# Causal attention of a transformer block in one slot per pair of heads instead of two steps

## The diff under test

Each pair of heads is one slot in place of two steps. In a slot TensorE makes the scores of tiles 1 and 2, turns the first head (all three chunks), makes the scores of tiles 0 and 3, turns the second head, makes all of the values of the pair before (in one part, not two), then the items of the slot, the projection, and the transposes of a row's norm where there are any. The other engines' lists follow that order. The score tiles 0 and 1 now use banks 0 and 1 and tiles 2 and 3 banks 2 and 3; the items share those four banks; each of the three chunks of a head's transposes has a bank (4, 5, 6), and the values use bank 4. The work that belongs to a row (gate, residual, moments, norm) moves to slots 2 to 5. The amount of computation is the same.

```diff
     ITEMS = [
-        [("k", 2, 0), ("v", 3, 0)],
-        [("q", 3, 0)],
-        [("k", 3, 0)],
-        [("q", 4, 0), ("v", 4, 0)],
-        [("k", 4, 0)],
-        [("q", 5, 0), ("v", 5, 0)],
-        [("k", 5, 0)],
-        [("q", 6, 0), ("v", 6, 0)],
-        [("k", 6, 0), ("v", 7, 0)],
-        [("q", 7, 0), ("h2", 0, -1)],
-        [("k", 7, 0), ("h", 0, 1)],
-        [("q", 0, 1)],
-        [("k", 0, 1), ("v", 0, 1)],
-        [("q", 1, 1), ("v", 1, 1)],
-        [("k", 1, 1)],
-        [("q", 2, 1), ("v", 2, 1)],
+        [("q", 2, 0), ("k", 2, 0), ("v", 3, 0)],
+        [("q", 3, 0), ("k", 3, 0), ("v", 4, 0)],
+        [("q", 4, 0), ("k", 4, 0), ("v", 5, 0)],
+        [("q", 5, 0), ("k", 5, 0), ("v", 6, 0)],
+        [("q", 6, 0), ("k", 6, 0), ("v", 7, 0)],
+        [("q", 7, 0), ("k", 7, 0)],
+        [("q", 0, 1), ("k", 0, 1), ("v", 0, 1), ("v", 1, 1)],
+        [("q", 1, 1), ("k", 1, 1), ("v", 2, 1)],
     ]
     ORDER = {
-        "pe": (
-            [("scores", 0), ("turn", 0), ("turn", 1), ("items", 0), ("scores", 1), ("turn", 2), ("items", 1),
-             ("values", 0), ("project", 0)],
-            [("scores", 0), ("turn", 0), ("turn", 1), ("items", 0), ("turn", 2), ("scores", 1), ("items", 1),
-             ("values", 0)],
-        ),
-        "act": (
-            [("turn", 0), ("scores", 0), ("items", 0), ("items", 1), ("scores", 1)],
-            [("turn", 0), ("scores", 0), ("scores", 1), ("items", 0), ("values", 0), ("items", 1)],
-        ),
-        "dve": (
-            [("scores", 0), ("turn", 1), ("items", 0), ("inverse", 0), ("scores", 1), ("items", 1), ("turn", 2)],
-            [("scores", 0), ("turn", 1), ("items", 0), ("inverse", 0), ("scores", 1), ("items", 1), ("turn", 2)],
-        ),
+        "pe": [("scores", 1), ("scores", 2), ("turn", 0), ("turn", 1), ("turn", 2), ("scores", 0), ("scores", 3),
+               ("turn", 3), ("turn", 4), ("turn", 5), ("values", 0), ("items", 0), ("project", 0), ("rows", 0)],
+        "act": [("scores", 1), ("turn", 0), ("scores", 2), ("turn", 3), ("scores", 0), ("scores", 3), ("values", 0),
+                ("items", 0)],
+        "dve": [("rows", 0), ("scores", 1), ("scores", 2), ("turn", 1), ("turn", 2), ("rows", 1), ("scores", 0),
+                ("inverse", 0), ("scores", 3), ("turn", 4), ("turn", 5), ("inverse", 1), ("items", 0), ("rows", 2)],
+        "pool": [("split", 0), ("inverse", 0), ("rows", 0), ("inverse", 1)],
     }
-    ACT_ITEMS = ("q", "v")
-    TILE_ORDER = ((0, 3), (1, 2))
-    AT = {
-        "project6": 0, "project7": 2, "gate": 3, "add": 4, "moments2": 4,
-        "root2": 7, "normal2": 7, "moments1": 6, "root1": 7, "normal1": 8,
-    }
-    FLAT = [(step, item) for step in range(H) for item in ITEMS[step]]
-    assert len(FLAT) % 2 == 0
-    H_STEP = next(step for step, item in FLAT if item[0] == "h")
+    TILE_ORDER = (1, 2, 0, 3)
+    H_SLOT = 6
...
-        def bank_of(n):
-            return ps[n % 2]
...
+        def items(b, s):
+            return [(kind, index, b + rel) for kind, index, rel in ITEMS[s] if there(b + rel)]
+        def bank_of(kind, index):
+            return {"q": 0, "k": 1, "v": 3 if index == 1 else 2, "h": 3, "h2": 3}[kind]
+        def scored(b, s):
+            return (b, s + 1) if s + 1 < PAIRS else (b + 1, 0)
+        def weighted(b, s):
+            return (b, s - 1) if s else (b - 1, PAIRS - 1)
+        def projected(b, s):
+            return (b, s - 2) if s >= 2 else (b - 1, PAIRS + s - 2)
...
-            def scores(b, pair, i):
-                if i == TILE_ORDER[1][0]:
-                    for kind in ("q", "k"):
-                        after(pe, act_item[kind] if kind in ACT_ITEMS else dve_item[kind], nth(kind, pair, b))
-                after(pe, dve_min, tile_count(b, pair, i, 0))
+            def scores(b, s, i):
+                row, pair = scored(b, s)
+                if i == 1:
+                    after(pe, act_item["q"], nth("q", pair, row))
+                    after(pe, dve_item["k"], nth("k", pair, row))
+                if i == 2:
+                    late = [index + rel * 2 * TILES for kind, index, rel in ITEMS[s - 1] if kind == "v"]
+                    if late:
+                        after(pe, act_item["v"], nth("v", late[-1], b - 1 if s == 0 else b))
+                    if s == 5:
+                        after(pe, dve_item["h2"], b)
+                    if s == 6 and there(b + 1):
+                        after(pe, dve_item["h"], b + 2)
+                if i in (0, 3):
+                    after(pe, dve_min, tile_count(row, pair, i, 0) - 2)
                 tok, keys = slice(i * P, (i + 1) * P), slice(0, (i + 1) * P)
                 for h in range(2):
                     half = slice(DH * h, DH * (h + 1))
-                    nc.tensor.matmul(ps[2 + h][:, keys], q_sb[pair % 2][half, tok], k_sb[pair % 2][half, keys],
+                    nc.tensor.matmul(ps[2 * (i // 2) + h][:, keys], q_sb[pair % 2][half, tok], k_sb[pair % 2][half, keys],
                                      start=True, stop=True).then_inc(pe_s, 1)
-            def values(b, pair, part):
-                if part == 0:
-                    if pair % (PAIRS // 2) == 0:
-                        after(pe, act_item["v"], nth("v", TILES * (pair * 2 // PAIRS) + TILES - 1, b))
-                    after(pe, act_pt, (b * PAIRS + pair) * 2 + 2)
-                    after(pe, act_att, b * PAIRS + pair)
+            def values(b, s):
+                row, pair = weighted(b, s)
+                if pair % (PAIRS // 2) == 0:
+                    after(pe, act_item["v"], nth("v", TILES * (pair * 2 // PAIRS) + TILES - 1, row))
+                if there(b):
+                    after(pe, act_pt, b * H + 2 * s + 2)
                 else:
-                    after(pe, dve_pt, (b * PAIRS + pair) * 4 + 4)
-                for j in ((0,) if part == 0 else (1, 2, 3)):
+                    after(pe, act_att, row * PAIRS + pair)
+                after(pe, dve_pt, (row * PAIRS + pair) * 4 + 4)
+                for j in range(TILES):
                     for h in range(2):
                         head = pair * 2 + h
                         v = slice(head % (H // 2) * DH, (head % (H // 2) + 1) * DH)
-                        last = nc.tensor.matmul(ps[6][h * DH:(h + 1) * DH, j * P:S], v_sb[head * 2 // H][:, j, v],
+                        last = nc.tensor.matmul(ps[4][h * DH:(h + 1) * DH, j * P:S], v_sb[head * 2 // H][:, j, v],
                                                 pt[head % 4][:, PT_OFF[j]:PT_OFF[j] + S - j * P],
-                                                start=(j == 0), stop=(j == 3))
-                if part == 1:
-                    last.then_inc(pe_pv, 1)
+                                                start=(j == 0), stop=(j == TILES - 1))
+                last.then_inc(pe_pv, 1)
             def turn(b, u, c):
-                if c == 0:
+                if u % 2 == 0 and c == 0:
                     after(pe, pool_prob, (b * PAIRS + u // 2) * 2 + 2)
-                if c == 2:
-                    after(pe, act_pt, b * H + u + 1)
+                    after(pe, act_att, b * PAIRS + u // 2 - 1)
+                elif c == 0:
+                    after(pe, act_pt, b * H + u)
                 else:
-                    after(pe, dve_pt, (b * H + u) * 2 + c - 1)
-                bank = ps[4 + (u * 3 + c) % 2]
+                    after(pe, dve_pt, (b * H + u - 1) * 2 + c)
                 for z, (i, j) in enumerate(CHUNKS[c][0]):
                     col = P_OFF[i] + j * P
-                    last = nc.tensor.transpose(bank[:, z * P:(z + 1) * P], prob[:, u % 4, col:col + P], ident[:, :])
+                    last = nc.tensor.transpose(ps[4 + c][:, z * P:(z + 1) * P], prob[:, u % 4, col:col + P], ident[:, :])
                 last.then_inc(pe_t, 1)
...
+            def step(b, s):
+                for part, i in ORDER["pe"]:
+                    if part == "scores" and there(scored(b, s)[0]):
+                        scores(b, s, i)
                     if part == "turn" and there(b):
-                        turn(b, u, i)
-                    if part == "values" and there(weighted(b, u)[0]):
-                        values(*weighted(b, u), u % 2)
+                        turn(b, 2 * s + i // 3, i % 3)
+                        if s == 2 and i == 2 and there(b - 1):
+                            turn_gated(b - 1)
+                    if part == "values" and there(weighted(b, s)[0]):
+                        values(b, s)
                     if part == "items":
-                        for what in (todo[1:] if i else todo[:1]):
-                            item(b, *what)
-                    if part == "project":
-                        if u == AT["project6"] and there(b - 1):
-                            project(b - 1, PAIRS - 2)
-                        if u == AT["project7"] and there(b - 1):
-                            project(b - 1, PAIRS - 1)
```

(217 more changed lines are left out.)

111 lines of the change are left out of this document (38 added, 73 removed).

## The computation

```python
h = _layernorm(x, axis=-1) * (1 + ca) + sa
# attention
q = jnp.einsum('bpm,hmd->bphd', x, Q_w) + Q_b
k = jnp.einsum('bpm,hmd->bphd', x, K_w) + K_b
v = jnp.einsum('bpm,hmd->bphd', x, V_w) + V_b
logits = jnp.einsum('bqhd,bkhd->bhqk', q, k) / math.sqrt(D_HEAD)
logits = jnp.where(causal, NEG_MASK, logits)
scores = jax.nn.softmax(logits, axis=-1)
attn = jnp.einsum('bhqk,bkhd->bqhd', scores, v)
attn = jnp.einsum('bqhd,hdm->bqm', attn, O_w) + O_b
x = x + ga * attn
h = _layernorm(x, axis=-1) * (1 + cb) + sb
x = x + gb * _L0_ffn_ref(h, ...)        # four rounds, four experts, top 2
```

## Where the time went without the edit

| what | before |
|---|---|
| median of 3 runs | 1540.72 us (1540.67 to 1541.1) |
| the profiled execution's own time | 1541.04 us |
| its span | 1539.3 us |
| TensorE (PE) busy | 1495.2 us, 97% |
| VectorE (DVE) busy | 1024.4 us, 67% |
| ScalarE (ACT) busy | 1073.7 us, 70% |
| GpSimd (POOL) busy | 648.4 us, 42% |
| mean granted TensorE clock | 0.991 |

### Its profile

The page is one execution under the profiler, slowest core; times in us unless marked ns, Lnnn a source line. Parts: engine busy times, 40 slices in busy tenths (PEclk is TensorE's granted clock), DMA queues, the critical chain, the costliest instruction groups (busy, mean ns, idle before and its releaser), DMA issues.

```text
span 1539.3 us, 28200 instructions
## 1 busy us (share of the span) xinstructions
PE 1495.2 (97%) x7694; PEld 1036.4 (67%) x7694; DVE 1024.4 (67%) x2737; ACT 1073.7 (70%) x2460; POOL 648.4 (42%) x875
## 2 busy tenths in 40 slices
PE   6999999999999999999899999999999999999998
PEld 3555555555555555555478887878878788788886
DVE  4666757666675766766567676666766667767665
ACT  4666666666666666666567877878778787787775
POOL 3554555555555655655523323223232232232332
PEclk9999999999999999999999999999999999999999
DMA  7000000000000000000011111101111011110111
GB/s 175 2 1 1 2 1 0 1 0 0 1 0 1 0 0 1 0 1 1 1 50 34 55 45 46 63 28 55 52 38 62 28 55 55 35 62 32 51 56 42
DMA packets 35623, 43.64 MB, mean 28 GB/s; under 512 B 11285, under 2 KB 16970, under 8 KB 35530
## 3 DMA queue, kind: packets, MB, share of 16 engines
q1 hardware_dynamic: 35386, 42.28, 8.6%
q10 hardware_dynamic: 144, 0.39, 0.1%
HBM read 40.31 MB, written 2.36 MB: 28 GB/s over the span
## 4 chain that ended last, share of the span: by engine, by line
PE 83%; issue 7%; POOL 2%; DVE 2%; ACT 2%; DVEq 0%; POOLq 0%; ACTq 0%
PE bank L492 12%; PE bank L523 10%; PE bank L507 10%; PE bank L636 6%; PE bank L612 6%; PE bank L638 6%; PE bank L637 6%; PE bank L614 6%; PE bank L613 6%; PE bank L451 5%; PE bank L453 4%; PE bank L452 4%; POOL cur L1188 2%; PE bank L597 1%; PE bank L622 1%
## 5 line engine op out<-in xcount | busy, mean ns | idle before, releaser
L1015 DVE TENSOR_TENSOR hid_lo<-bank,hid_hi 128x512 fp32r<-128x512 f32 x512 | 340.8, 688 | 223.9 <-ACT hid_hi L780 215.4
L775 ACT ACTIVATE bank<-bank,biasT 128x512 f32<-128x512 f32 x512 | 340.0, 664 | 169.4 <-PE bank L614 166.9
L1188 POOL TENSOR_TENSOR cur<-cur,share 128x512 f32<-128x512 f32 x128 | 165.0, 1289 | 519.4 <-DVE share L1023 519.2
L723 ACT ACTIVATE prob<-neg_s,negmax 128x256 f32<-128x256 f32 (+3 forms) x512 | 284.0, 558 | 137.4 <-DVE negmax L858 137.3
L858 DVE CUSTOM_DVE_ANT_0 neg_s<-bank,mask 128x256 f32<-128x256 f32 (+3 forms) x512 | 238.2, 490 | 212.8 <-PE bank L492 142.5
L1129 POOL TENSOR_SCALAR prob<-prob,rinv 128x256 f32<-128x256 f32 (+3 forms) x512 | 262.8, 532 | 180.9 <-DVE rinv L872 179.2
L780 ACT CAST hid_hi<-bank 128x512 fp32r<-128x512 f32 x512 | 290.9, 602 | 0.0
L492 PE MATMUL bank<-k_sb,q_sb 64*128 64x256 f32 (+3 forms) x1024 | 209.0, 485 | 6.9 <-DVE negmax L858 6.6
L612 PE MATMUL bank<-cur_hi,w_hi 128*128 128x512 f32 x512 | 204.7, 400 | 9.5 <-DVE hid_lo L1015 7.7
L636 PE MATMUL bank<-hid_hi,w_hi 128*128 128x512 f32 x512 | 204.4, 399 | 1.3 <-DVE share L1023 1.3
L613 PE MATMUL bank<-cur_lo,w_hi 128*128 128x512 f32 x512 | 201.0, 393 | 0.0
(11 more groups left out here) (125 smaller groups left out, 1947.7 us busy)
## 6 DMA issues: line engine op xcount, KB each, us to landing
cwb<-expert_weights SPq DMA_DIRECT2D x128, 256.0 KB, 3.7
out_x<-x_sb SPq DMA_DIRECT2D x8, 256.0 KB, 2.3
w_raw<-in_L_ffn_W SPq DMA_DIRECT2D x1, 1024.0 KB, 13.4
prob<-in_L_attn_Q_w SPq DMA_DIRECT2D x1, 512.0 KB, 5.7
prob<-in_L_attn_K_w SPq DMA_DIRECT2D x1, 512.0 KB, 7.4
prob<-in_L_attn_V_w SPq DMA_DIRECT2D x1, 512.0 KB, 4.4
prob<-in_L_attn_O_w SPq DMA_DIRECT2D x1, 512.0 KB, 5.9
expert_weights<-cwT SPq DMA_DIRECT2D x32, 8.0 KB
```

Of the source, the lines that this page charges most:

```text
L775: nc.scalar.activation(ps[c][:, :], ps[c][:, :], ACT.Gelu_apprx_tanh, bias=biasT[:, b1:b1 + 1]).then_inc(act_hid, 1)
L1015: nc.vector.tensor_tensor(hid_lo[n % 2][:, c, :], ps[c][:, :], hid_hi[n % 2][:, c, :].bitcast(F32), ALU.subtract).then_inc(dve_lo, 1)
```

## Expected

TensorE was taken to set attention's pace, losing time where the kind of matmul changes. Savings of 38 us less 6 for bank 4 waits and 16 for row work gave 1524 us, 1499 to 1546 for 8 times in 10.

## Timing with the edit

| what | before | after |
|---|---|---|
| median | 1540.91 us (1540.67 to 1543.34, 4 runs) | 1516.62 us (1515.46 to 1519.55, 4 runs) |
| span of the profiled execution | 1539.3 us | 1514.8 us |
| PE busy | 1495.2 us, 97% | 1448.4 us, 96% |
| POOL, DVE, ACT busy | 648.4, 1024.4, 1073.7 us | 646.5, 1011.6, 1086.9 us |

What follows compares the result with a forecast made beforehand.

Steps and rivals of the forecast that it cites:

- Changes cost time, and a pair saves some 0.6 us: TensorE in attention: fewer changes between kinds of matmul save some 0.6 us a pair, 38 us over 64 pairs.
- the second score tile still pays 0.06 us: Scores on TensorE: a second tile behind the first was estimated to cost 0.06 of the 0.21 us entry.
- The values' wait for bank 4 costs 0.1 us a pair: Values directly behind transposes need bank 4 copied out by ScalarE: 0.1 us per pair, 6 us in all.
- The row work costs 2 us a row: Slots 2 to 4: row work ahead of VectorE's score work delays TensorE's next scores, 2 us a row, 16 in all.
- The sum's 16 us: Net gain forecast for the whole kernel, all from attention: 38 - 6 - 16 = 16 us less.
- 38 less 22: Attention: 38 us saved by fewer changes, less 6 for the bank 4 wait and 16 for row work.
- Consecutive tiles still pay: Scores in attention: consecutive tiles still pay the whole 0.21 us, taking 19 us off the gain.
- the delays run on through a slot: VectorE's delays in attention run on through a slot, as each list follows strictly behind TensorE; no separate size given.
- the way to 1550 us: Strongest opposing case: whole entry cost for consecutive score tiles plus VectorE's delays running on, ending at 1550 us; slower given 0.20.

## Review

### Why the prediction was right in its direction and too small in its gain

The main cause of the 24.3 us is that TensorE changes between kinds of matmul less often. The kernel makes scores on 64 rows of the array, values on 64 columns, and transposes and projections on the whole of it. Before, a pair went through 11 such changes (10 where no item stood between the scores and the values), after it 6. With the order of TensorE's scores and transposes alone put back, to 10 changes, and banks and all other engines' lists left as changed, the kernel took 1538.86 us against 1516.62 with the change and 1541.76 before. That nearly the whole gain was gone is in part a coincidence. In the profiled executions this order alone is worth 19.2 us in the 63 pairs between attention's first and last. The rest of the change (slots, banks, the other engines' lists, the joined values) gained 10.4 us at attention's two ends, whichever order TensorE had, and lost 6.8 us in the pairs.

In the middle of a row the three kernels took 11.25, 11.02 and 10.51 us a pair, the last with 0.10 us of waiting in it. So a change cost 0.15 to 0.17 us on the average. By kind it was 0.21 us into scores, 0.14 from scores to transposes and 0.20 from scores or values to a projection. The Trainium skill ("TensorEngine Tiling (Array Packing)", section Key Properties) states that changing the tiling mode, and not just the tile, drains the engine. The trace agrees that such a change costs and that a second tile in the same mode does not: two score tiles in one run, 640 keys, pay the 0.21 us of entry once (1.28 us), and the same tiles in two runs pay it twice (0.63 and 0.85 us). That the time is a drain the trace does not show.

Point by point:

- "Changes cost time, and a pair saves some 0.6 us", before any new wait: right in mechanism, and too small. A pair saved 0.74 us with the new wait of 0.10 already taken off (11.25 to 10.51), so 0.84. The term that was left out is the change from scores to a projection, 0.43 us before in place of 0.23: a pair entered its projections twice from another kind of matmul and now does so once. Added up from the chains of waits, the scores saved 0.36 us a pair (2.95 to 2.59; forecast 0.30), the transposes 0.15 (forecast 0.14), the values 0.09 (forecast 0.15; 0.16 with TensorE's order put back), and the projections 0.23 (forecast nothing). The estimate that the second score tile still pays 0.06 us was wrong; it pays nothing.
- "The values' wait for bank 4 costs 0.1 us a pair": borne out, 0.10 us between transposes and values in the chain of after, although the profile names nothing that ended it. ScalarE's copy out of bank 4 ended at 400.45 us and the values started at 400.57. In the kernel with TensorE's order put back, where this copy ended over a microsecond ahead of the values, there is no such gap.
- "The row work costs 2 us a row": this term was mis-sized. Slot 3 with its two sets of moments (VectorE's statistics for two layer norms) lost 2.05 us (12.56 against 10.51), as forecast. But slots 0, 5 and 6 had another 2.5 us of waits between them, and 4.7 us of the 5.9 that the pairs save in a row were given back in all. The largest of the others was not foreseen: VectorE's jump back to the loop's head, 1.16 us in slot 0. Before, TensorE waited 0.48 us behind that jump. With VectorE's loop written out TensorE's wait in slot 0 was gone and the kernel took 1512.15 us. Three rows of the profiled execution also lost 1.4 us each at a lower granted clock.
- The sum's 16 us came out of 38 less 22, spread evenly over all pairs. In truth 12.4 us came in the 63 pairs between the first and the last, and 10.4 us at attention's two ends, which the sum did not count: 6.4 us ahead of the first transposes and 4.0 us behind the last pair's. That the forecast came as near as it did is thus partly luck: its pairs gave less than it said, and the ends made up for that. The ends' gain comes from the slots, the banks or the other engines' lists and not from fewer changes, as it stayed with TensorE's order put back. At the start the two kernels make their first scores within 0.1 us (18.25 and 18.32). Before then had TensorE wait 0.40 us for VectorE's extremes on two shared banks and 0.94 us for ScalarE's copy of q, and from 25 to 30 us the clock granted to it was 0.50, which is the 1.2 GHz level; a wait of 1.62 us for the extremes fell into that stretch. After stayed at 1.00 (2.4 GHz). How much of the 6.4 us is the clock and how much the banks was not tried apart.
- "Consecutive tiles still pay" and "the delays run on through a slot", the way to 1550 us: the first did not happen. The second did where VectorE's row work was left in one slot: with both sets of moments moved behind the first head's copies the delay only reached the next slot, and the kernel took 1522.0 us. With the sets in two different slots it took 1503.61 us.

That fewer changes are not enough by themselves was shown on the kernel before. With its two parts of values made in one run, two changes fewer, a pair without waits fell from 11.05 to 10.70 us, and yet the kernel took 1550.08 us: TensorE came back sooner to the two banks that VectorE had not read yet, and its rows grew by 0.5 us. The four banks for the scores would be what lets the changed kernel keep the saved time. That fits, but was not tried by itself.

### What to carry to other kernels

Count how often TensorE goes between 64-row, 64-column and full-array matmuls; each change cost 0.14 to 0.21 us here, hidden inside a busy share of 99%. A line through two lengths of the same matmul shows it, and so does the first matmul behind a change. Count every kind of change: the one left out of the sum was worth 0.23 us a pair. When TensorE's order gets tighter, the slack of every other engine in a slot shrinks by the same amount: work that belongs to a whole row must be spread so that no slot gets more than its slack. Here moving it within its slot only moved the wait (1522.0 us), and spreading it over two slots took it away (1503.61 us). Compare slot with slot, not total with total, to see what was saved and what was given back.

### What the runs showed of the hardware that was not expected

- Around the jump back to the head of its attention loop VectorE stood idle for 2.56 us after the change and 2.41 before, and 1.41 us with the loop written out, when it waited for TensorE's scores. So the jump held VectorE up for 1.15 us more than the scores did, and TensorE lost 1.16 us in slot 0 (11.67 against 10.51). The Trainium skill ("Advanced Engine Details and Errata", section Control Flow Timing) gives about 51 ns for a branch and 108 ns for a compare and branch. The measured gap is many times that, so it holds more than the branch instruction.
- Writing that loop out, in attention only, made the experts' stage 8.0 us longer, with unexplained waits of VectorE of up to 5.2 us in place of 3.5, 12.0 us of them in all in place of 7.2.
- Waits of TensorE of only 1.2 and 0.5 us, less than 1 us apart, were followed by a lower clock in three rows of the profiled execution after the change, and not in the next two rows:

```profile
140.00:150.00 10.00, 8.30 (x43) 5.15 (x43) 9.01 (x40) 5.22 (x16) 4.55 (x8) 0.83 0.01 2
...
230.00:240.00 10.00, 8.30 (x45) 5.61 (x44) 7.57 (x35) 4.73 (x12) 4.35 (x7) 0.94 0.00 1
240.00:250.00 10.00, 10.00 (x59) 6.55 (x59) 4.96 (x17) 6.45 (x18) 7.48 (x12) 0.89 0.00 0
...
330.00:340.00 10.00, 10.00 (x50) 5.95 (x46) 4.66 (x16) 5.68 (x16) 7.92 (x12) 0.83 0.00 1
```

  The third column from the end is the granted clock; 0.83 over 10 us means that a part of them ran at 1.2 GHz. Those rows took 91.8 to 92.1 us against 90.4 and 90.5. With the moments in different slots every 100 us of attention between 100 and 700 us shows 1.00.
